# Frame one-hots of a graph network kernel: one tensor_tensor for two tiles in place of two tensor_scalar operations

### Which function is being tuned?

```python
edge_index = jnp.stack([src, dst])
h = relu(layernorm(x)); x = x + _L0_gnn_ref(h, L0_weight, L0_h_bias, L0_loop_weight, src, dst, edge_type_16)
h = relu(layernorm(x)); x = x + _L1_gnn_ref(h, src, dst, L1_W, L1_b)
h = relu(layernorm(x)); x = x + _L2_gnn_ref(h, edge_attr_32, src, dst, ...)
h = relu(layernorm(x)); x = x + _L3_gnn_ref(h, edge_index, edge_attr_32, u, batch0, ...)
# L0: m = xproj[etype, src]; agg = segment_sum(m, dst); agg + h_bias + feat @ loop_weight
# L1: agg = segment_sum(feature[src], dst); concatenate([feature, agg]) @ W.T + b
```

### What does the change do?

The two tiles of a pair get their frame one-hots from one tensor_tensor (is_equal) over both, instead of one tensor_scalar for each. `frame_key` becomes float16 and holds each key twice, side by side, so that the last dimension of every operand is two adjacent elements. In the setup the keys are written with two ScalarE copies instead of one.

```diff
--- before.py
+++ after.py
@@ -168,7 +168,7 @@
         layer0 = ExitStack()
         idx_rel = sb("idx_rel", [P, (G + PER) * TILES], I32, layer0)
         low_key = sb("low_key", [P, DENSE_TILES], F32, layer0)
-        frame_key = sb("frame_key", [P, DENSE_TILES], F32, layer0)
+        frame_key = sb("frame_key", [P, DENSE_TILES, 2], F16, layer0)
         count_iota = sb("count_iota", [P, HI * FRAME_MAX], F16, layer0)
 
         with ExitStack() as early:
@@ -575,12 +575,20 @@
                 for n, (to, _, c) in enumerate(lists):
                     act.wait_ge(turned, n + 1)
                     turned_lists = turn_ps[n % 4][:, :].rearrange("p (u g) -> p u g", u=TILES)
-                    if to is low_key or to is frame_key:
+                    if to is low_key:
                         groups = rows_of(c)
-                        nc.scalar.activation(
+                        nc.scalar.copy(
                             to[:, c * GE:c * GE + groups * TILES].rearrange("p (g u) -> p u g", u=TILES),
-                            turned_lists[:, :, 0:groups], ACT.Copy,
-                            bias=-1.0 if to is frame_key else 0.0).then_inc(evacuated, 1)
+                            turned_lists[:, :, 0:groups]).then_inc(evacuated, 1)
+                        continue
+                    if to is frame_key:
+
+                        groups = rows_of(c)
+                        keys = to[:, c * GE:c * GE + groups * TILES, :].rearrange("p (g u) t -> p u g t", u=TILES)
+                        for t in range(2):
+                            last = nc.scalar.activation(keys[:, :, :, t], turned_lists[:, :, 0:groups], ACT.Copy,
+                                                        bias=-1.0)
+                        last.then_inc(evacuated, 1)
                         continue
                     if to is frame_base:
                         groups = rows_of(c)
@@ -1572,11 +1580,12 @@
                         if fw < shape_of(r - HOT)[1]:
 
                             nc.vector.memset(frame_hot[j][:, :, HI * fw:PIECES * PIECE * FRAME_MAX], 1.0)
-                    for v in range(2):
-                        tile = 2 * r + v
-                        last = nc.vector.tensor_scalar(frame_hot[j][:, v, 0:HI * fw], count_iota[:, 0:HI * fw],
-                                                       frame_key[:, tile:tile + 1], None, ALU.is_equal)
-                    last.then_inc(hot_ready, 1)
+                    shape = [P, 2, HI * fw // 2, 2]
+                    nc.vector.tensor_tensor(
+                        frame_hot[j][:, :, 0:HI * fw].rearrange("p v (c t) -> p v c t", t=2),
+                        count_iota[:, 0:HI * fw].rearrange("p (c t) -> p c t", t=2).unsqueeze(1).to_broadcast(shape),
+                        frame_key[:, 2 * r:2 * r + 2, :].unsqueeze(2).to_broadcast(shape),
+                        ALU.is_equal).then_inc(hot_ready, 1)
 
                 def certify_to(k):
                     while certs[0] < k:
```

### Where does the old version spend its time?

How to read it: one execution, slowest core, us unless ns; L and a number is a source line. 1 busy time by engine, 2 the same in 40 slices (tenths; PEclk the granted TensorE clock), 3 DMA queues, 4 the chain that set the end, 5 groups by cost and what they waited for, 6 DMA issues and landing times. The chain is left out here.

```text
span 6902.3 us, 77858 instructions
## 1 busy us (share of the span) xinstructions
PE 4634.4 (67%) x24814; PEld 2964.7 (43%) x24815; DVE 2445.1 (35%) x6394; ACT 2051.8 (30%) x3761; POOL 3973.7 (58%) x4128
## 2 busy tenths in 40 slices
PE   6666666556677664877765667766666667668875
PEld 3344443333333332343434555555555555533332
DVE  6544343333434343333342222222222323333323
ACT  5333333333465662000012333333333333200000
POOL 0466666666665555655425666666666665556553
PEclk8655666767666666988777888888788787888887
DMA  5433332222333333655422222222222222255552
GB/s 208 160 69 74 74 78 75 77 76 79 88 109 105 102 107 117 214 178 186 163 81 57 67 68 69 69 69 68 68 70 68 69 69 67 65 175 201 199 185 82
DMA packets 571727, 725.68 MB, mean 105 GB/s; under 512 B 180309, under 2 KB 471610, under 8 KB 551884
## 3 DMA queue, kind: packets, MB, share of 16 engines
q1 hardware_dynamic: 372282, 506.05, 21.8%
q0 software_dynamic: 131072, 185.86, 11.0%
q10 hardware_dynamic: 67986, 28.96, 1.6%
HBM read 518.78 MB, written 201.58 MB: 104 GB/s over the span
## 5 line engine op out<-in xcount | busy, mean ns | idle before, releaser
L1127 POOL DMA_INDIRECT layer_msg<-rel_table,idx_rel x1536 | 1526.2, 994 | 874.7 <-issue 419.8
L1127 POOL DMA_INDIRECT layer_msg<-snd_table,idx_src x1536 | 1455.2, 947 | 981.5 <-issue 402.3
L1838 PE MATMUL layer_sum_ps<-layer_sel,layer_msg 128*128 128x128 f32 (+14 forms) x8192 | 1111.8, 288 | 924.3 <-ACT layer_msg L1327 464.4
L1862 PE MATMUL layer_unit_ps<-layer_frame_hot,layer_low_hot 128*128 128x350 bf16 (+9 forms) x3792 | 1116.0, 442 | 755.7 <-ACT layer_frames L1347 414.7
L1838 PEld LDWEIGHTS layer_sum_ps<-layer_sel,layer_msg 128*97 128x97 f32 (+2 forms) x8192 | 1047.3, 206 | 1083.8 <-issue 690.6
L1347 ACT CAST layer_frames<-layer_unit_ps 128x700 fp8e4<-128x700 f32 (+9 forms) x1268 | 954.6, 785 | 1343.4 <-PE layer_unit_ps L1862 588.3
L1127 POOL DMA_INDIRECT layer_msg<-h_table,idx_src x896 | 850.3, 949 | 690.3 <-PE layer_sum_ps L1838 257.6
L1878 PE MATMUL layer_panel_ps<-layer_piece,layer_pairs 128*128 128x504 fp8e4 (+9 forms) x3920 | 968.1, 403 | 130.2 <-issue 90.4
L1862 PEld LDWEIGHTS layer_unit_ps<-layer_frame_hot,layer_low_hot 128*128 128x128 bf16 x3792 | 397.6, 125 | 1306.1 <-issue 586.0
L1878 PEld LDWEIGHTS layer_panel_ps<-layer_piece,layer_pairs 128*128 128x128 f16 x3920 | 395.7, 104 | 647.7 <-issue 286.7
L1538 DVE TENSOR_TENSOR acc<-acc,layer_sum_ps 64x64 f32 (+15 forms) x632 | 130.5, 207 | 1483.7 <-DMA rel_table<-first_rows 567.4
(11 more groups left out here) (238 smaller groups left out, 3750.5 us busy)
## 6 DMA issues: line engine op xcount, KB each, us to landing
layer_piece<-counts SPq DMA_DIRECT2D x48, 1575.0 KB
layer_attr<-in_edge_attr_dram SPq DMA_DIRECT2D x790, 64.0 KB
rel_table<-first_rows SPq DMA_DIRECT2D x98, 512.0 KB, 2.7
layer_piece<-counts SPq DMA_DIRECT2D x24, 1500.0 KB
layer_piece<-counts SPq DMA_DIRECT2D x16, 1593.8 KB
layer_rcv<-rcv_table SPq DMA_DIRECT2D x396, 64.0 KB
layer_piece<-counts SPq DMA_DIRECT2D x16, 1543.8 KB
layer_msg<-rel_table,idx_rel POOLq DMA_INDIRECT x1536
```

The lines of the kernel that those rows point to most:

```text
L1127: nc.gpsimd.indirect_dma_start(msg[g][:, u, 0:2 * D if dense else width], None, of, bass.IndirectOffsetOnAxis(ap=idx[:, at:at + 1], axis=0 ...
L1838: last = nc.tensor.matmul(sum_ps[g % 2][0:sums, 0:span], msg[g][:, u, c0:c1], sel[j][:, u, 0:span], start=n_part == 0, stop=n_part == len( ...
L1862: last = nc.tensor.matmul(unit_ps[unit % 2][:, half * 512:half * 512 + cols], low_hot[k % HOT][:, 2 * (r % 2) + v, :], frame_hot[j][:, v, ...
```

### How fast was the old version?

| what | before |
|---|---|
| median of 3 runs | 6884.95 us (6874.65 to 6897.35) |
| the profiled execution, its own time | 6904.11 us |
| its span, mean granted TensorE clock | 6902.3 us, 0.753 |
| PE, DVE, ACT, POOL busy | 4634.4, 2445.1, 2051.8, 3973.7 us |

### What was predicted before the run?

No engine was taken as full in layer 0, GpSimd nearest with some 1,950 of 2,370 us. 6885 us less 45 for faster gathers plus 25 for later one-hots gave 6865 us, range 6790 to 6975.

### Did it help?

Run time went up by 0.8%.

| what | before | after |
|---|---|---|
| median of 10 runs each | 6888.79 us (6870.09 to 6910.42) | 6945.11 us (6926.66 to 6954.66) |
| ratio | | 1.008, 95% interval 1.0064 to 1.0096 |
| the profiled execution, its own time | 6904.11 us | 6943.54 us |
| its span, mean granted clock | 6902.3 us, 0.753 | 6941.7 us, 0.761 |

The kernel became 0.8% slower, some 56 us by the medians. The profiled executions lie only 39 us apart; the single execution of before was one of its longer ones.

The account below looks back on a forecast made before the run.

Parts of the forecast that it names:

- The length of the operation: VectorE's frame one-hots, layer 0: 1.58 us a pair in place of 1.18, all from 615 to about 810 us, 195 us more.
- The relief of the gathers: GpSimd, layer 0: 1,511 gathers from 994 to 947 ns, 71 us less, some 45 us of that reaching the end.
- What the tensor_scalar did to the gathers: Layer 0: tensor_scalar may stretch gathers to 994 ns, against 947 ns in layer 2, where no such tensor_scalar runs.
- credit of 45 us for 71 us less: Layer 0: of 71 us off GpSimd by shorter gathers, some 45 us were to come off the kernel's time.
- The later one-hots: TensorE, layer 0: 119 waits for one-hots, 0.4 us more on each, at most 50 us, some 25 us charged.
- main case: Whole kernel: 45 us back from faster gathers against some 25 us of later one-hots, giving 6865 us.
- way to slower: Layer 0: longer one-hots exposed at all 119 TensorE waits while gathers keep their time, 6885 + 50 = 6935 us.

### Why was the prediction wrong?

**The outcome and its main cause.** The kernel became 0.8% slower (6888.79 to 6945.11 us, 56 us), mainly because the tensor_tensor keeps VectorE longer than the two tensor_scalars did. One-hots took 563 us of VectorE in layer 0 and take 806 us. With added time alone the loss was 0.53% (an operation as long as the new one, one input in PSUM, half of the columns not made, gathers at 945 ns) and 0.31% (a third tensor_scalar for most pairs, 197 us of the 243, gathers at 990 ns, result whole). These are 22 to 37 us. With the paired operation cut to fewer columns and so to 606 us of VectorE, gathers still held (1117 ns) and the new setup kept, there was no loss (0.9991 of the kernel before on the same chip, though at a higher clock, as told below). The rest is smaller: 7.5 us of setup, seen in the trace, and gathers held by the operation, about 16 us as the difference between 0.76% with both inputs in SBUF and 0.53% with one in PSUM. The largest values, 37 + 16 + 7.5, sum to some 60 us beside 56 measured; how the 56 divide between VectorE's time and the held gathers stays open within their intervals.

**The length of the operation: right; what it adds: too small.** Half of the float32 rate was assumed, 0.52 ns an element and 149 ns fixed, and 1.58 us for two tiles of fw 14; measured were 0.52 ns, 156 ns and 1583 ns. The sum of some 810 us was 806 us. But the 615 us that this was set against were durations added up, and back-to-back operations overlap: VectorE was busy with the old one-hots for 563 us. So it got 243 us more, not 195. The Trainium skill, page "VectorE: DVE Perf Modes", section "The perf-mode tier table", lists tensor_tensor on bf16 in SBUF with a cap of 2x and tensor_scalar with one of 4x. The trace agrees, here with float16 inputs and bf16 outputs: 0.52 ns an element against 1.04 of the float32 form, and 0.254 ns of the tensor_scalar.

**The relief of the gathers: the step that failed.** The prediction said that the tensor_tensor is free of GpSimd, so that gathers go from 994 to 947 ns and about 45 of 71 us come back. They went to 1242 ns instead. The argument rested on the float32 one-hots (`low_hot`), which kept to 666 to 691 ns beside gathers. That showed only that VectorE isn't delayed; it said nothing of what it does to GpSimd. And `low_hot` reads `window_iota`, which lies in PSUM, so it wasn't the same form: the operand's place could be read in the code (`window_iota = ps(...)`). The same operation of the same length gave gathers of 945 ns with one input in PSUM and 1239 ns with both in SBUF. The Trainium skill, page "SBUF — State Buffer", section "Who interferes with whom", says that a VectorE instruction with two SBUF inputs contends with a GpSimd instruction that reads SBUF. These gathers, whose row numbers lie in SBUF, agree: 945 against 1239 ns.

**What the tensor_scalar did to the gathers was read rightly; its worth wasn't shown.** Gathers at 994 ns against 947 were a real cost of GpSimd's time: with an operation that had one input in PSUM they took 945 ns. But GpSimd had 436 us of waits in layer 0. With the paired operation cut to 606 us of VectorE and gathers at 1117 ns, the kernel took 0.9991 of the time of before (0.9977 to 1.0005). As 190 us more of gathers cost nothing there, a credit of 45 us for 71 us less has no support; that it was near zero is an inference, as no run has free gathers with VectorE's time of before. Only at 1242 ns, with waits down to 55 us, did GpSimd nearly fill the stage.

**TensorE's clock: not in the sum.** Where gathers were held, TensorE waited for them and was granted a higher clock. From before to after, its waits for gathers ahead of the sums in layer 0 went from none to 325 us, its mean granted clock there from 0.65 to 0.69, and its one-hot products from 442 to 425 ns. With the same operation and length, both inputs in SBUF against one in PSUM, it was 291 us of such waits against none, 0.753 against 0.745 over the whole execution, and 430 against 449 ns. With 606 us of VectorE and gathers at 1117 ns it was 96 us of such waits and 0.754 against 0.747 of the kernel before on the same chip. So the small net cost of the held gathers stands beside a gain by the clock. That the waits brought the clock wasn't tested by itself, and how much loss there would be at an equal clock, no run shows.

**The later one-hots: about the right size, by another path.** The prediction charged 25 us in its main case and 50 in its way to slower, by 119 waits of TensorE for one-hots times 0.4 us. The measured 22 to 37 us for VectorE alone are near the 25, which is luck in part: the row of TensorE's waits for one-hots didn't rise (147 us before; 142 with one input in PSUM; 127 with the third tensor_scalar). VectorE runs its program in order and goes to the next select and addition only behind its one-hots. With one input in PSUM it worked 209 us more between 240 and 2730 us, and its idle time ahead of the additions fell from 1118 to 978 us. So some 140 of the 209 us went into time in which it had waited. The two executions differ in speed (the unchanged part behind layer 0 took 4,229 and 4,273 us), so the remaining 69 us can't be set against the loss of 37. Which wait carries the loss isn't settled by these traces.

**The setup: not priced.** Keys written twice as float16 took 2.4 to 2.8 us for 512 elements in place of 1.1, and there are twice as many of these writes. They sit ahead of everything in layer 0, and its first gather moved from 238.1 to 245.6 us.

**The way to slower.** It named 6935 us by the one-hots alone with the gathers unchanged. The result is 10 us beyond; it lacked the setup and the held gathers. Slower got a chance of 0.33, although GpSimd's 436 us of waits already spoke against the credit for faster gathers.

### What carries over to other kernels?

Before an operation is called free of another engine, compare where its operands lie, and look at the other engine's durations beside it, not at its own. On an engine that has waits, a longer instruction can cost nothing, as 190 us more of gathers did here; so credit relief there only where a run or a wait of another engine shows that it reaches the end. A fused operation that runs at half the rate of the two it replaces gains only their fixed costs (here 2 x 234 against 156 ns). By durations it breaks even at the smallest width here (fw 6: 768 against 766 ns) and loses at the larger ones. Since the two old operations also overlapped, add up busy time and not durations: VectorE got 243 us more, not 195.

### What did the runs show of the hardware?

In the kernel after, 439 of the 447 gathers that began inside the tensor_tensor with both inputs in SBUF took more than 0.96 us. All but 5 of these ended 0.81 to 0.84 us behind that operation or the like one that followed at once. The longest gather took 4.08 us with one operation for two tiles, and 4.73 us with one for each tile. With one input in PSUM none of the gathers that began inside it took over 0.96 us.

Beside four back-to-back tensor_scalars in the kernel before, some gathers got in (1.17 to 1.18 us, ended 0.37 us ahead of the end of the fourth), and others were held through all four (1.69 to 1.84 us, ended 0.12 us behind the fourth). The mean of all gathers was 994 ns.

ScalarE's four writes of 512 float16 elements from PSUM took 2.45 to 2.76 us, against 1.08 and 1.12 us for two of 512 float32 elements, although both put one element every 16 bytes.
